# Graph attention with its norm shifts and biases carried by the projection, and expert weights prepared by groups of two

### Which function is being tuned?

```python
for i in range(3):                                   # L0 gnn
    identity = h
    y = gat_conv(h, src, dst, w_l[i], a_s[i], a_d[i], b_l[i])
    #   p = (h @ w).reshape(N, 4, 64); s = sum(p * a_src); d = sum(p * a_dst)
    #   out = segment_sum(p[src] * alpha, dst) + bias,   sum of alpha over a node = 1
    y = elu(y)
    y = layer_norm(y, g_l[i], bt_l[i])               # ... * g + bt
    h = y + identity
x = x + L0_gnn(...) + L0_mix(...)
# experts, E = 8, with xn = layernorm(x):
w = softmax(xn @ Wr + br)
h = relu(bn(xn @ W1[e] + b1[e])); h = relu(bn(h @ W2[e] + b2[e])); y = h @ Wo[e] + bo[e]
x = x + sum_e(w[e] * y[e])
```

### Which lines change?

The norm's shift `bt` of a layer is no longer added to the rows. The stored hidden rows lack it, and its effect on the next layer's projection is added there: the sum of the shifts so far, projected with the next weights, plus the next layer's bias, is one line `shift`, which a product with a row of ones adds to each projected tile in PSUM; the scores get their part of it on VectorE as they are copied. As attention weights sum to one, the layer bias is carried by the projected rows too, in layers 1 and 2. Scaling and residual add at the norm's end become one instruction per tile (`finish_onto`). The expert stage adds the sum of the three shifts to its rows.
There the weights come in groups of two experts, with ScalarE writing the high part and VectorE the low part; the rows are loaded ahead of the weights, only the first group of each matrix is cut ahead of the first unit, the others are cut inside it, and the loop over units is entered from the second unit.

```diff
+    def finish_onto(self, nc, p, out, data, base):
+
+        u = p % UNROLL
+        nc.vector.wait_ge(self.s_centred, p + 1)
+        for i in range(PAIR):
+            last = nc.vector.scalar_tensor_tensor(out[:, i, :], data[:, i, :], self.rstd[:, u, i:i + 1], base[:, i, :], ALU.mult, ALU.add)
+        return last
...
+        if layer:
+            self.c_col = sb("c_col", [P, layer, HALVES])
+            self.b_row = sb("b_row", [1, D])
+            self.ones = sb("ones", [1, P])
+            self.shift = sb("shift", [1, D + 2 * GAT_HEADS])
+            self.sc_shift = sb("sc_shift", [P, 2 * GAT_HEADS])
+            self.s_c, self.s_col, self.s_line, self.s_shift, self.s_spread, self.s_lined = (
+                sem(f"p_{n}") for n in ("c", "col", "line", "shift", "spread", "lined"))
...
+        if self.layer:
+            with self.nc.allow_non_contiguous_dma(reason="shift by partition"):
+                for i in range(self.layer):
+                    sp.dma_start(self.c_col[:, i, :], self.io["L0_gnn_bt_l"][i].rearrange("(a p) -> p a", p=P)).then_inc(self.s_c, 16)
+            sp.dma_start(self.b_row[:, :], self.io["L0_gnn_b_l"][self.layer].unsqueeze(0)).then_inc(self.s_c, 16)
...
+        if not self.layer:
+            return
+        nc.vector.memset(self.ones[:, :], 1.0).then_inc(self.s_col, 1)
+        dve.wait_ge(self.s_c, 16 * (self.layer + 1))
+        for i in range(1, self.layer):
+            nc.vector.tensor_tensor(self.c_col[:, 0, :], self.c_col[:, 0, :], self.c_col[:, i, :], ALU.add).then_inc(self.s_col, 1)
+            dve.wait_ge(self.s_col, i + 1)
+        dve.wait_ge(self.s_line, 1)
+        nc.vector.tensor_tensor(self.shift[:, 0:D], self.score_bank[0:1, 0:D], self.b_row[:, :], ALU.add)
+        nc.vector.tensor_copy(self.shift[:, D:], self.score_bank[0:1, D:D + 2 * GAT_HEADS]).then_inc(self.s_shift, 1)
+        dve.wait_ge(self.s_spread, 1)
+        nc.vector.tensor_copy(self.sc_shift[:, :], self.score_bank[:, 0:2 * GAT_HEADS]).then_inc(self.s_lined, 1)
+        dve.wait_ge(self.s_lined, 1)
 
     def start_pe(self, pe):
         pe.wait_ge(self.s_wa, 1)
+        if not self.layer:
+            return
+        mm, S = self.nc.tensor.matmul, 2 * GAT_HEADS
+        pe.wait_ge(self.s_c, 16 * (self.layer + 1))
+        pe.wait_ge(self.s_col, self.layer)
+        for out, rhs in ((self.score_bank[0:1, 0:D], self.w), (self.score_bank[0:1, D:D + S], self.wa)):
+            for k in range(HALVES):
+                last = mm(out, self.c_col[:, 0, k:k + 1], rhs[:, k, :], start=(k == 0), stop=(k == HALVES - 1))
+        last.then_inc(self.s_line, 1)
+        pe.wait_ge(self.s_shift, 1)
+        mm(self.score_bank[:, 0:S], self.ones[:, :], self.shift[:, D:], start=True, stop=True).then_inc(self.s_spread, 1)
+        pe.wait_ge(self.s_lined, 1)
...
-        project_pair(self.nc, bank, self.ht[:, u], self.w)
+        if self.layer:
+            for i in range(PAIR):
+                out = bank[:, i * D:(i + 1) * D]
+                for k in range(HALVES):
+                    self.nc.tensor.matmul(out, self.ht[:, u, k, i * P:(i + 1) * P], self.w[:, k, :], start=(k == 0), stop=False)
+                self.nc.tensor.matmul(out, self.ones[:, :], self.shift[:, 0:D], start=False, stop=True)
+        else:
+            project_pair(self.nc, bank, self.ht[:, u], self.w)
...
-        self.nc.vector.tensor_copy(self.row[:, u0:u0 + size, :, D:].rearrange("p u i h -> p (u i) h"), sc[:, :, 0:GAT_HEADS])
-        self.nc.vector.tensor_copy(self.scores[:, pairs[0] * PAIR:(pairs[-1] + 1) * PAIR, :], sc).then_inc(self.s_sc, size)
+        tiles = size * PAIR
+        row = self.row[:, u0:u0 + size, :, D:].rearrange("p u i h -> p (u i) h")
+        scores = self.scores[:, pairs[0] * PAIR:(pairs[-1] + 1) * PAIR, :]
+        if self.layer:
+            add = self.sc_shift[:, :].unsqueeze(1)
+            self.nc.vector.tensor_tensor(row, sc[:, :, 0:GAT_HEADS], add[:, :, 0:GAT_HEADS].to_broadcast([P, tiles, GAT_HEADS]), ALU.add)
+            self.nc.vector.tensor_tensor(scores, sc, add.to_broadcast([P, tiles, 2 * GAT_HEADS]), ALU.add).then_inc(self.s_sc, size)
+        else:
+            self.nc.vector.tensor_copy(row, sc[:, :, 0:GAT_HEADS])
+            self.nc.vector.tensor_copy(scores, sc).then_inc(self.s_sc, size)
...
-        rows = {n: sb(n, [P, D]) for n in ("b_l", "g_l", "bt_l")}
+        rows = {n: sb(n, [P, D]) for n in (("g_l",) if layer else ("b_l", "g_l"))}
...
-                        elif name == "finish":
-                            ln.finish(nc, p, yp, rows["bt_l"]).then_inc(s_ya, 1)
...
-                            dve.wait_ge(s_ya, p + 1)
                             dve.wait_ge(s_old[p % DEEP], landed(p))
                             if p >= UNROLL:
                                 dve.wait_ge(s_sent[u], reuse(p))
                                 if project:
                                     dve.wait_ge(project.s_ht, p + 1 - UNROLL)
-                            nc.vector.tensor_tensor(h[:, u], old[:, p % DEEP], yp, ALU.add).then_inc(s_h, 1)
+                            ln.finish_onto(nc, p, h[:, u], yp, old[:, p % DEEP]).then_inc(s_h, 1)
...
-                        if name == "sums":
+                        if name == "sums" and not layer:
                             dve.wait_ge(s_yf, p + 1)
                             nc.vector.tensor_tensor(yp, yp, both(rows["b_l"][:, :]), ALU.add).then_inc(s_yb, 1)
...
-                            act.wait_ge(s_yb, p + 1)
+                            act.wait_ge(s_yf if layer else s_yb, p + 1)
...
+        AT_ONCE = 2
+        W_GROUPS = E // AT_ONCE
+        SPARE = [(0, 1)] + [(j, g) for g in range(2, W_GROUPS) for j in range(3)]
+        s_wg = [space.sems(f"s_w{j}g", W_GROUPS) for j in range(3)]
+        spare = sb("spare", [P, 2, AT_ONCE * HALVES * D])
...
+        shifts = [(xn[:, i, :], rows_of(io["L0_gnn_bt_l"][i])) for i in range(GAT_LAYERS)]
...
+        def whole(j, g):
+
+            if g == 0:
+                flat = (h12[:, 0, 1], h12[:, 1, 0], h12[:, 1, 1])[j].rearrange("p a n -> p (a n)")
+            elif (j, g) in SPARE:
+                flat = spare[:, SPARE.index((j, g)) % 2]
+            else:
+                flat = (x, h)[j - 1][:, 1].rearrange("p i d -> p (i d)")
+            return flat.rearrange("p (e a d) -> p e a d", e=AT_ONCE, a=HALVES)
+
+        def experts(g):
+            return slice(g * AT_ONCE, (g + 1) * AT_ONCE)
+
+        def group_due(e):
+
+            if e % 2 == 0:
+                return [(0, e // AT_ONCE + 1)] if e // AT_ONCE + 1 < W_GROUPS else []
+            return [(j, (e + 1) // AT_ONCE) for j in (1, 2)] if (e + 1) // AT_ONCE < W_GROUPS else []
...
+                load(sp, 0, slice(0, QUAD))
+                for to, frm in shifts:
+                    sp.dma_start(to, frm).then_inc(s_shift, 16)
+                for j in range(3):
+                    load_weight(j, 0)
                 with nc.allow_non_contiguous_dma(reason="small routing weights"):
                     for to, frm in loads:
                         sp.dma_start(to, frm).then_inc(s_w, 16)
-                for j, (to, frm) in enumerate(w_loads):
-                    if j == 2:
-                        sp.wait_ge(s_cutw, 1)
-                    sp.dma_start(to, frm).then_inc(s_wj[j], 16)
-                sp.wait_ge(s_cutw, 2)
-                for s in range(2):
-                    load(sp, s, slice(s * QUAD, (s + 1) * QUAD))
+                for j in range(3):
+                    load_weight(j, 1)
+                load_weight(0, 2)
+                load_weight(1, 2)
+                for j in (1, 2):
+                    sp.wait_ge(s_cutw[j], 2)
+                load(sp, 1, slice(QUAD, 2 * QUAD))
+                load_weight(2, 2)
+                for j in range(3):
+                    load_weight(j, 3)
...
+                def cut_weights(j, g):
+
+                    dve.wait_ge(s_high[j], g + 1)
+                    low_part(w_low[j][:, experts(g), :, :], whole(j, g), w_high[j][:, experts(g), :, :]).then_inc(s_cutw[j], 1)
...
                 def front_start(s, loaded):
 
                     dve.wait_ge(s_x[s], loaded)
                     c.done(nc.vector.tensor_tensor(x[:, s], x[:, s], h[:, s], ALU.add))
+                    c.done(nc.vector.tensor_tensor(x[:, s], x[:, s], after_gat[:, :].unsqueeze(1).to_broadcast([P, QUAD, D]), ALU.add))
...
+                        if cutting:
+                            for j, g in group_due(e):
+                                cut_weights(j, g)
...
-                for j in range(3):
-                    dve.wait_ge(s_wj[j], 16)
-                    high_part(w_high[j][:, :, :, :], w[j % 2]).then_inc(s_andw, 1)
-                    dve.wait_ge(s_andw, j + 1)
-                    low_part(w_low[j][:, :, :, :], w[j % 2], w_high[j][:, :, :, :]).then_inc(s_cutw, 1)
-                    if j == 1:
-                        front_start(0, 32)
-                        front_statistics(0)
```

(130 more changed lines are left out.)

### Where does the old version spend its time?

The page is one execution under the profiler, slowest core; times in us unless marked ns, Lnnn a source line. Parts: engine busy times, 40 slices in busy tenths (PEclk is TensorE's granted clock), DMA queues, the critical chain, the costliest instruction groups (busy, mean ns, idle before and its releaser), DMA issues. The chain is left out here.

```text
span 7090.2 us, 94647 instructions
## 1 busy us (share of the span) xinstructions
PE 5306.6 (75%) x22314; PEld 3782.7 (53%) x22314; DVE 4834.4 (68%) x13189; ACT 4173.6 (59%) x13543; POOL 3652.1 (52%) x3571
## 2 busy tenths in 40 slices
PE   1768888655888886568888525999989787877688
PEld 1645555333555654545555305888874566655346
DVE  5756666684777777767777686666761677778673
ACT  4569888875898988578989772333336222111132
POOL 3377777727777773577777700000000677777301
PEclk8878888876999998779999867999999898888789
DMA  6444444435444443454444432000007534333302
GB/s 176 125 125 118 117 117 118 109 120 147 119 121 122 121 117 104 131 141 121 120 122 118 110 108 67 18 18 27 18 23 272 164 115 126 108 108 99 109 16 74
DMA packets 483976, 763.34 MB, mean 108 GB/s; under 512 B 85543, under 2 KB 360696, under 8 KB 483512
## 3 DMA queue, kind: packets, MB, share of 16 engines
q0 software_dynamic: 166320, 446.82, 23.2%
q1 hardware_dynamic: 317335, 313.36, 14.1%
HBM read 622.82 MB, written 146.27 MB: 108 GB/s over the span
## 5 line engine op out<-in xcount | busy, mean ns | idle before, releaser
L1796 POOL DMA_INDIRECT gm_got<-scratch_feat,keep_src_tab x2490 | 2499.7, 1004 | 777.1 <-issue 669.0
L2012 ACT ACTIVATE gm_got<-gm_got 128x64 f32<-128x64 f32 x9960 | 2425.3, 335 | 5.9 <-DVE gm_got L1931 5.9
L2062 PE MATMUL gm_bank<-gm_got,gm_onehot 128*128 128x264 f32 x4980 | 1781.5, 463 | 399.2 <-DVE gat_acc L1956 219.7
L2062 PEld LDWEIGHTS gm_bank<-gm_got,gm_onehot 128*128 128x128 f32 x4980 | 928.2, 215 | 921.7 <-DVE gat_acc L1956 363.2
L1956 DVE TENSOR_TENSOR gat_acc<-gat_acc,gm_bank 128x264 f32 x2490 | 1060.0, 426 | 511.9 <-PE gm_bank L2062 236.7
L1114 POOL DMA_INDIRECT mix1a_got<-scratch_rel_feat,layer_rel_tab x240 | 241.6, 1007 | 1524.4 <-issue 1522.9
L1114 POOL DMA_INDIRECT mix1b_got<-scratch_rel_feat,layer_rel_tab x590 | 596.2, 1011 | 189.7 <-issue 185.7
L1171 PE MATMUL mix1b_m_bank<-mix1b_got,mix1b_onehot 128*128 128x256 f32 x1180 | 381.8, 459 | 156.5 <-DVE layer_acc L1145 135.2
L837 POOL DMA_INDIRECT scratch_first<-gat_scores,keep_first_pos x150 | 220.6, 1471 | 465.9 <-DVE gat_scores L820 424.4
L1963 DVE TENSOR_TENSOR gm_onehot<-keep_iota_row,keep_dst_tab 128x896 f32<-128x896 f32 x357 | 386.9, 1084 | 25.9 <-PE gm_bank L2062 21.9
L1171 PEld LDWEIGHTS mix1b_m_bank<-mix1b_got,mix1b_onehot 128*128 128x128 f32 x1180 | 244.1, 225 | 260.6 <-DVE mix1b_onehot L1123 168.8
(11 more groups left out here) (557 smaller groups left out, 10730.9 us busy)
## 6 DMA issues: line engine op xcount, KB each, us to landing
scratch_rel_feat<-rel_out SPq DMA_DIRECT2D x50, 1024.0 KB, 6.2
gm_got<-scratch_feat,keep_src_tab POOLq DMA_INDIRECT x2490
gm_flags<-scratch_flags SPq DMA_DIRECT2D x90, 280.0 KB
gf_feat<-scratch_feat SPq DMA_DIRECT2D x75, 256.0 KB, 4.7
gf_old<-scratch_hidden SPq DMA_DIRECT2D x75, 256.0 KB, 5.2
scratch_hidden<-gf_h SPq DMA_DIRECT2D x75, 256.0 KB, 4.3
scratch_feat<-gf_row SPq DMA_DIRECT2D x50, 260.0 KB, 4.0
gm_x<-scratch_x SPq DMA_DIRECT2D x50, 256.0 KB
```

The lines of the kernel that those rows point to most:

```text
L1796: nc.gpsimd.indirect_dma_start(out=got[:, place // GROUPS, place % GROUPS * GROUP + j, 0:GAT_ROW], out_offset=None, in_=dram["feat"][layer ...
L2012: last = nc.scalar.activation(rows, rows, ACT.Copy, scale=got[:, b, i, D + h:D + h + 1])
L2062: nc.tensor.matmul(bank[i % BANKS][:, 0:GAT_SUM], onehot[:, i % HOTS, :], got[:, v[1] % B, i, :], start=True, stop=True).then_inc(s_sum, 1)
```

### How fast was the old version?

| | |
|---|---|
| time, median of 3 (lowest to highest) | 7079.64 us (7078.04 to 7087.32) |
| profiled execution: time, span | 7092.03 us, 7090.2 us |
| granted clock of TensorE, mean | 0.861 |
| busy in the whole span: PE, DVE, ACT, POOL | 5306.6, 4834.4, 4173.6, 3652.1 us |
| first and last start of the first op of `gat_finish` (L2156, three times) | 1459.8 and 4126.4 us |
| last residual add of the third `gat_finish` | 4274.6 us |

### What was expected?

VectorE was taken to bound the third layer end, a loop through TensorE the first two. Third end -31, first +14, second +8, experts -16 us: -25 us against 7079.6 us, so 7055 us, range 7030 to 7077.

### Faster or slower?

The kernel now needs 2.4% more time.

The changed kernel takes 7250.35 us (median; 7247.03 to 7264.83), beside 7084.81 us for the kernel before in the same session: ratio 1.0237, 95% interval 1.0225 to 1.0248. It is slower by 165.5 us, where 25 us of gain were forecast, and far outside the stated range.

What follows compares the result with a forecast made beforehand.

Steps and rivals of the forecast that it cites:

- the two stages: First two layer ends: VectorE loses 15.5 and 31 us of work, but TensorE's loop takes over; net +14 and +8 us.
- the price of the one-row product: Projections of the first two layer ends: four added instructions a pair, estimated at 1 us a pair, 2 when cold.
- The loop through TensorE: First two layer ends: elu total and moments, root and copy, five longer pairs; about 27 us a group, saving about 1.
- The other side: TensorE limits both projecting stages, partly at half clock (+25 us each), first expert unit stalls: 7098 us; slower by over 0.2%: 0.08.
- The third layer end: Third layer-ending stage, without projection: VectorE never idles long, so residual and bias adds come off whole, -31 us.
- The expert stage: Loading rows first starts it 22 us sooner; weight cutting, a row-buffer wait and adds give back 6 us: -16 us.

### Why was the forecast wrong?

**The main cause.** In both projecting stages the 128-row projection of each tile is followed by a product of one row, which adds the line of shifts and biases. At every such change between a one-row and a 128-row tile the weight load no longer runs ahead (0.65 us of idle load engine, four times a pair), and with the two kinds mixed like this TensorE's granted clock stays at its lower level, 1.2 GHz: 0.51 of full speed over 120 us where it was 0.77. A pair of tiles went from 2.62 us to 8.02 us on TensorE, VectorE came to wait for it for 155.8 us of the first stage (29.2 us before), and the two stages grew by 114.4 and 106.4 us. Shown by runs: the one-row product alone, put into the kernel before with a row of zeros, took 7336.24 us beside 7092.51 us, 244 us more; beside the same 7092.51 us the changed kernel without it took 7036.19 us, and 7065.13 us with the product made 128 rows high; with all one-row products of a group issued in a row it took 7063.69 us beside 7081.88 us.

The Trainium skill, page TensorEngine Tiling (Array Packing), section Key Properties, says "Mode switching requires drain", and under Available Configurations it lists row tiles of 32, 64 and 128 rows. Taken together, a product of one row or of 64 rows can change the mode and one of 96 rows can't, as it fits no tile below 128; the traces agree: a gap of 0.65 us with 1 and 64 rows (7250.35 and 7267.49 us), none with 96 and 128 (7067.88 and 7065.13 us).

**The step that failed** is the price of the one-row product in the first two layer ends: "four such instructions, by estimate 1 us a pair and 2 when cold". It was taken from the eight full-height projection instructions beside it (1.97 us), as if a product cost by its columns alone and as if the clock would still rise within each group as it did before. With it the two stages were put at +14 and +8 us; they came out at +114.4 and +106.4 us. With full height that price is right: 3.49 us a pair instead of 2.62 us, 0.87 us for the product. With one row the surplus is 5.4 us a pair. Of these, 0.87 us is the product. Another 3.34 us is the clock: a pair with a 96-row product took 3.49 us at the fast pace and 6.83 us in a group that ran at the slow one, with no late weight load in either. The remaining 1.19 us, by the difference to 8.02 us, is the gaps. So most of the loss came through the clock and little through the gaps themselves.

**The loop through TensorE** was named as the new limit, rightly, but with 27 us a group of five pairs; the first projections of two successive groups start at 1520.00 and 1572.64 us, 52.6 us apart. With a 128-row product these two stages lose 10.6 and 6.4 us, near the 14 and 8 us that were forecast; without any product for the line they gain 5.8 and 1.8 us. That gain is small beside the 15.5 and 31 us of adds that left VectorE. In the first stage VectorE then waits 34.5 us for TensorE, 5.3 us more than before; where the rest of the saving went was not traced.

**The other side** was seen in kind and missed in size: TensorE as the limit through both stages, partly at half clock, was given 25 us a stage and 7098 us in all, and any slower outcome a chance of 0.08. The half clock was nearly total, and the cost was more than four times that. The profile before showed how much was at stake, though not that this would happen: a pair's projections took nearly twice as long whenever the clock was low (3.75 against 1.97 us), so a change that touches what TensorE runs between projections can cost the whole stage, not just the added work.

**The third layer end** lost both adds, as forecast: 148.9 us to 120.1 us by its first operation and last add, -28.8 us against the -31 us forecast; VectorE's waits for ScalarE's part of the elu rose by 1.2 us (1.2 to 2.4 us), and the rest of the difference was not traced.

**The expert stage** began 21.7 us earlier after the last add (52.5 to 30.8 us), against 22 us forecast, and this term held. From the first to the last expert product it took 5.9 us longer, against 6 us, but that is no confirmation: the same stretch took 970.9 and 993.4 us in two executions with the old expert code and 970.3 to 985.4 us in six with the new one. The 6 us lie within this spread.

Sum by the traces: 114.4 + 106.4 - 50.5 + 5.9 = 176.2 us, beside 177.2 us between the spans of the two profiled executions. The medians differ by 165.5 us; the profiled execution of the changed kernel, at 7269.16 us, is slower than its median.

**What stays open.** Every kernel that had frequent gaps had frequent changes of tile, so gaps that come from another cause were not tried. That the clock is kept down by the gap, and not by another effect of changing the tile or by low products lying among full ones (with 96 rows counting as full), is the reading that fits, not one that was isolated. The group of five pairs at 6.83 us each, with 96 rows and no gap, shows that gaps aren't needed for the lower clock.

### What carries over to other kernels?

A product with a single row is not free and not priced by its columns: between full-height products pad it with zero rows (96 and 128 rows worked here, 64 didn't), or issue all low ones in a row. Here either took the kernel from 7250 us to about 7065 us with the same result. When TensorE shows two paces in one stage, ask of each edit whether it keeps the fast one, before adding up instructions. A sum carried by TensorE instead of VectorE may not pay where TensorE is next in line: with a 128-row product the whole kernel won only 0.34%, and all of that came from the third layer end and the start of the experts, as the two projecting stages still grew by 10.6 and 6.4 us.

### What did the runs show that was not expected?

- The profile showed TensorE busy for 110.23 of 116 us while the granted clock was 0.51; a nearly full busy share is no sign of a full clock.
- 64 rows are as bad as one (finishes of 309.3 and 303.7 us, clock 0.51), 96 nearly as good as 128 (207.5 and 214.9 us beside 205.2 and 200.8 us, clock 0.85 and 0.87 in the first; kernels of 7067.88 and 7065.13 us).
- Rows of zeros cost as much as rows of numbers: the product of one row of zeros added 113.2 and 114.9 us to the two stages of the kernel before, and the product with the real line 120.2 and 108.2 us to those of the changed kernel without it (309.0 beside 188.8 us, 300.8 beside 192.6 us).
- One-row products in a row don't keep the clock from rising: after 5.48 us of them at the slow pace, a pair's projections were back at 1.97 us one pair later.
- A clock that had risen fell back among mixed one-row products. In the second projecting stage of the changed kernel, behind 20 full-height turns, the first four projection instructions ran at the fast pace, and the next four, one one-row product later, at the slow one:

```profile
3112.20 4.51 PE L538 MATMUL gf_p_ring<-keep_ident,gf_h 128*128 128x128 f32 x20
3119.21 1.21 PE L844 MATMUL gf_p_ring<-gf_w_l,gf_ht 128*128 128x256 f32 x4 [2.49 <-ACT gf_ht L834]
3120.35 1.22 PE L845 MATMUL gf_p_ring<-gf_shift,gf_ones 1*128 1x256 f32 x2
3121.49 2.07 PE L844 MATMUL gf_p_ring<-gf_w_l,gf_ht 128*128 128x256 f32 x4
```
